# A two-layer attention and mixture-of-experts kernel: barriers between stages removed, tile loops written out, one routing step moved earlier

## The diff under test

It has six parts.

1. `end_phase` and all waits on `phase` are gone. In their place stand waits for single events: SP waits for the scatters of `o_rows` (`s_os`), PE for the tile table, the masked keys, the last eviction or the copied weights, DVE for its weights, ACT for two constants.
2. `pipeline` has no loop: all 39 tiles are written out on every engine.
3. The pair 11 is chosen in step 16 instead of 17 and placed in step 17 instead of the tail. POOL's scatters of pairs 7 and 9 are written earlier, the normalising of pairs 13 and 15 is DVE's (before only 15's was), and DVE does `place` right behind `read_ranks` in every step.
4. `route` gets the tiles' rows from two sums over differences between experts, and tells SP (`rowsT`) as soon as they are there; experts and validity follow behind.
5. Evictions: batches 8 to 11 move from before `route` to behind it, 12 to 15 into the steps 2 to 5 of layer 0's expert stage, one each; `gate_weights` moves into step 6 of both expert stages.
6. ACT runs one gelu of one column after layer 0's attention and one exp after its experts, in buffers nobody reads, and normalises sequence 1 ahead of the first query eviction. Fillers: 34 in place of 12 and 42 in place of 30 in layer 0, 18 in place of 12 in layer 1, and at the start of layer 1's attention 2 in place of 4 and 4.

```
 def pipeline(eng, n, lead, deep, step):
-    trips = (n - lead) // UN
-    for s in range(lead):
-        step(Step(s))
-    with eng.Fori(0, trips) as i:
-        for u in range(UN):
-            step(Step(lead + u, i))
-    for s in range(lead + trips * UN, n + deep):
+    for s in range(n + deep):
         step(Step(s))
...
-        def end_phase(eng):
-            eng.drain().then_inc(phase, 1)
...
         def chosen(s):
+            if s.c >= B:
+                return THIRD if s.c == B else None
             return s.back(6) if live_pair(s.back(6)) else None
         def placed(s):
+            if s.c > B:
+                return THIRD
             return s.back(7) if live_pair(s.back(7)) else None
...
             def load_tiles(l):
-                hear(sp, f"tiles{l}")
+                hear(sp, f"rowsT{l}")
...
-            sp.wait_ge(phase, 8)
+            for r in range(UN):
+                sp.wait_ge(s_os[0][r], 16 * len(range(r, NT, UN)))
             attention()
...  POOL, step
+                    if live_pair(b4) and b4.c < B - 3:
                         S["rs2"].wait(pool, b4)
...
+                    if s.c == B:
+                        placed_rows(FOURTH.back(2))
+                        scatter(FOURTH.back(2), 1)
+                    if s.c == B + 1:
+                        scatter(FOURTH, 1)
...
+                    if s.c == B:
+                        placed_rows(FOURTH)
+                        scatter(FOURTH, 0)
+                    if s.c == B + 1:
+                        placed_rows(THIRD)
+                        scatter(THIRD, 0)
                 def tail():
-                    counted(THIRD)
-                    placed_rows(THIRD)
-                    scatter(THIRD, 0, (0,))
+                    scatter(THIRD, 1)
                     deviations(LAST)
-                    scatter(THIRD, 0, (1,))
-                    scatter(THIRD, 1, (0,))
                     counted(PRIOR)
-                    scatter(THIRD, 1, (1,))
...  POOL, between the stages
                 tail()
-                end_phase(pool)
-                pool.wait_ge(phase, 4 + 8 * l)
                 scatter_tiles(l)
-                if l == 0:
-                    end_phase(pool)
-                    pool.wait_ge(phase, 8)
...  PE
                 def warm_up(s):
-                    if s < 2:
-                        unread(bank[2][:, :], 4)
+                    if s == 0:
+                        unread(bank[2][:, :], 2)
...
+                    if s.c == B:
+                        logits(THIRD, bank[7])
...
                 tail()
+                unread(bank[2 if l == 0 else 4][:, :], 34 if l == 0 else 18)
+                hear(pe, f"tiles{l}")
                 if l == 0:
-                    hear(pe, "kza1_1")
-                unread(bank[4][:, :], 12)
-                end_phase(pe)
-                pe.wait_ge(phase, 4 + 8 * l)
+                    for g in range(3):
+                        hear(pe, f"kza1_{g}")
+                else:
+                    pe.wait_ge(w_copied, 2 * E)
                 pipeline(pe, NT, 8, 2, experts(l))
                 if l == 0:
                     for b in range(8):
                         vals(1, b, bank[3 + b // 4][:, b % 4 * NC * G * HD:])
-                    end_phase(pe)
-                    unread(bank[0][:, :], 30)
-                    pe.wait_ge(phase, 8)
+                    S["oc"].wait(pe, Step(NT - 1))
+                    unread(bank[0][:, :], 42)
...  ACT
+                    if l == 0:
+                        act.activation(preload[:, 0:1], zero_row[:, 0:1], ACT.Gelu_apprx_tanh)
...
                 if l == 0:
-                    end_phase(act)
-                    act.wait_ge(phase, 8)
+                    act.activation(preload[:, 1:2], zero_row[:, 0:1], ACT.Exp)
...  DVE, route
-                link(tt(fE[:, :], cE[:, :], tE[:, :], ALU.subtract))
+                link(dve.scalar_tensor_tensor(dA[:, :], tE[:, :], float(-P), region7[:, :], ALU.mult, ALU.add))
+                link(tt(dB[:, :], region7[:, :], nE[:, :], ALU.subtract))
+                link(tt(dB[:, 0:E - 1], dB[:, 0:E - 1], nE[:, 1:E], ALU.add))
                 link(tt(t8a[:, :, :], inner(iotat[:, :], E), bc3(cE[:, :], NT), ALU.is_ge))
+                link(tt(t8b[:, :, :], t8a[:, :, :], bc3(dA[:, :], NT), ALU.mult))
+                total(t_up[:, :], t8b[:, :, :])
+                link(tt(t8b[:, :, :], t8a[:, :, :], bc3(dB[:, :], NT), ALU.mult))
+                total(t_end[:, :], t8b[:, :, :])
+                link(tt(t_up[:, :], t_up[:, :], first_row[:, :], ALU.add))
+                link(dve.scalar_tensor_tensor(t_row[:, :], t_end[:, :], nE[:, 0:1], t_up[:, :], ALU.add, ALU.min))
+                link(dve.tensor_copy(r_row[:, :], t_row[:, :]))
+                tell(dve, f"rowsT{l}")
                 total(t_e[:, :], t8a[:, :, :])
...  DVE, experts
+                    if l == 0 and 2 <= s.c < 6:
+                        kept_from((s.c + 10,), bank[7][:, (s.c - 2) * NC * G * HD:], B + 4 + s.c - 2)
+                    if s.c == 6:
+                        gate_weights(l)
...  DVE, between the stages
                 tail()
-                if l == 0:
-                    kept_from(range(8, 12), bank[5], B)
                 S = layers[l]
                 S["f4"].wait(dve, LAST)
                 route(l)
                 if l == 0:
-                    kept_from(range(12, B), bank[7], B + 4)
-                gate_weights(l)
-                end_phase(dve)
-                dve.wait_ge(phase, 4 + 8 * l)
+                    kept_from(range(8, 12), bank[5], B)
...
```

More of the change, by code:

```diff
@@ L1465, in tail @@
                     choose(PRIOR)
-                    S["rs2"].wait(dve, LAST)
-                    for j in range(2):
-                        dve.tensor_scalar(xfa[:, LAST.c - 1 + j, 0:D], x[:, seq(LAST.back(1 - j))], fmv[:, j, 0:1],
-                                          frs[:, j, 1:2], ALU.subtract, ALU.mult).then_inc(S["f2"].sem, 1)
+                    normalised(LAST)
                     read_ranks(PRIOR)
```

87 lines of the change are left out of this document (47 added, 40 removed).

## What the kernel has to compute

```
x = x + tanh(g_xattn[0]) * xattn0(layernorm(x), ctx)     # 16 heads of 8
x = x + tanh(g_ffn[0])   * moe0(layernorm(x))
x = x + tanh(g_xattn[1]) * xattn1(layernorm(x), ctx, ctx)
x = x + tanh(g_ffn[1])   * moe1(layernorm(x))

def moe0(t):                       # moe1: relu, biases, its own LayerNorm at the end
    p = softmax(t @ gate_w)        # 8 experts
    w, i = top_k(p, 2); w = w / sum(w)
    h = gelu(t @ w1[e])            # 128 -> 512
    return sum over the 2 experts of w * (h @ w2[e])   # 512 -> 128
```

## The kernel as it stood

| what | us |
|---|---|
| runs, median | 483.57 |
| profiled execution | 483.31 |
| its span in the trace | 481.5 |
| PE busy | 392.5 (81%) |
| DVE busy | 334.6 (69%) |
| POOL busy | 233.4 (48%) |
| ACT busy | 213.5 (44%) |

### Its profile

The page is one execution under the profiler, slowest core; times in us unless marked ns, Lnnn a source line. Parts: engine busy times, 40 slices in busy tenths (PEclk is TensorE's granted clock), DMA queues, the critical chain, the costliest instruction groups (busy, mean ns, idle before and its releaser), DMA issues.

```text
span 481.5 us, 17026 instructions
## 1 busy us (share of the span) xinstructions
PE 392.5 (81%) x5380; PEld 307.2 (64%) x5416; DVE 334.6 (69%) x1259; ACT 213.5 (44%) x608; POOL 233.4 (48%) x370
## 2 busy tenths in 40 slices
PE   8699999998749999999489988898849999998000
PEld 4356666665529999996146665565738999998000
DVE  4568888888665666667349899988763666666592
ACT  3445444443614444440144544454434666666022
POOL 7213356658723455453203347776751444445266
PEclk9789999999668999999669999999886999999555
DMA  6967000001111222220300001001311222221611
GB/s 188 304 183 233 3 15 25 26 25 37 52 45 48 68 68 70 66 67 26 85 14 23 25 24 37 24 26 31 88 48 39 72 65 66 66 62 49 172 46 54
DMA packets 38674, 32.08 MB, mean 67 GB/s; under 512 B 6984, under 2 KB 32245, under 8 KB 38613
## 3 DMA queue, kind: packets, MB, share of 16 engines
q1 hardware_dynamic: 34069, 21.86, 16.8%
q0 software_dynamic: 4544, 9.41, 6.1%
HBM read 20.26 MB, written 10.99 MB: 65 GB/s over the span
## 4 chain that ended last, share of the span: by engine, by line
PE 50%; DVE 18%; POOL 11%; issue 10%; DMA 4%; ACT 3%; POOLq 1%; ACTq 1%; SPq 0%; DVEq 0%
PE bank L707 45%; DVE mx L1332 7%; POOL xg_rows L584 5%; PE bank L710 5%; DVE room L1400 2%; DVE x L1317 1%; DMA o_rows<-room,ids 1%; ACT room L1190 1%; POOLq L341 1%; POOL wa L684 1%; DVE mxp L1341 1%; DMA xg_rows<-xfa,slots 1%; ACTq L1187 1%; DMA room<-xg_rows 1%; DVE stats L1300 1%
## 5 line engine op out<-in xcount | busy, mean ns | idle before, releaser
L657 POOL DMA_INDIRECT o_rows<-room,ids x78 | 77.2, 989 | 99.8 <-DVE room L1565 49.3
L707 PE MATMUL bank<-room 128*128 128x128 f32 x624 | 87.4, 285 | 2.5 <-ACT room L1190 2.0
L707 PE MATMUL bank<-wa,room 128*128 x624 | 84.3, 279 | 0.2 <-ACT room L1185 0.2
L707 PEld LDWEIGHTS bank<-room 128*128 128x128 f32 x624 | 79.3, 199 | 5.6 <-ACT room L1190 3.2
L707 PEld LDWEIGHTS bank<-wa,room 128*128 128x128 f32 x624 | 77.5, 195 | 0.8 <-issue 0.7
L584 POOL DMA_INDIRECT xg_rows<-xfa,slots x64 | 64.4, 1007 | 19.9 <-issue 19.6
L1332 DVE TENSOR_REDUCE mx<-bank 128x4 f32<-128x324 f32 x128 | 54.3, 487 | 22.8 <-PE bank L707 22.3
L1103 ACT ACTIVATE room<-bank 128x384 f32<-128x384 f32 x128 | 52.4, 496 | 26.1 <-PE bank L707 26.1
L1539 DVE COPY room<-wa 128x512 f32 x78 | 33.3, 427 | 42.9 <-issue 33.3
L1058 ACT ACTIVATE room<-bank 128x128 f32<-128x128 f32 (+1 forms) x110 | 31.1, 282 | 63.8 <-PE bank L710 63.8
L1190 ACT ACTIVATE room<-bank,b_cols 128x128 f32<-128x128 f32 x156 | 44.5, 368 | 29.4 <-PE bank L707 29.0
(11 more groups left out here) (192 smaller groups left out, 667.6 us busy)
## 6 DMA issues: line engine op xcount, KB each, us to landing
room<-xg_rows SPq DMA_DIRECT2D x78, 65.5 KB, 1.8
wa<-in_L_ffn_w SPq DMA_DIRECT2D x1, 2048.0 KB, 10.3
wb<-in_L_ffn_W SPq DMA_DIRECT2D x1, 2048.0 KB, 16.8
ob<-o_rows SPq DMA_DIRECT2D x32, 64.0 KB, 1.9
wb<-o_rows SPq DMA_DIRECT2D x6, 256.0 KB, 4.6
o_rows<-room,ids POOLq DMA_INDIRECT x78, 2.3
x<-in_x SPq DMA_DIRECT2D x4, 256.0 KB, 4.7
xg_rows<-xfa,slots POOLq DMA_INDIRECT x64
```

Source lines behind the costliest of these rows:

```text
L657: pool.indirect_dma_start(out=o_dram[l], in_=o_sb[t.slot(UN)][:, :], in_offset=None, out_offset=bass.IndirectOffsetOnAxis(ap=ids[t.slot(UN ...
L707: return pe.matmul(out_, lhsT, rhs, start=start, stop=stop)
```

## On the chip

Run time went down by 3.1%.

| what | us |
|---|---|
| changed kernel, median of 4 runs (466.62 to 469.04) | 467.15 |
| kernel before, beside it, median of 4 (480.08 to 483.91) | 482.98 |
| ratio, 95% interval | 0.969 (0.964 to 0.974) |
| profiled execution of the changed kernel, its span | 469.04, 467.3 |

A forecast was written before the change was run, and what follows sets the result against it. TensorE was taken to wait at the three attention/expert borders, with PE alone the chain inside expert stages. Gains 3.7 - 0.4 + 1.3 + 4.0 + 7.0 + 5.1 = 20.7 us off 483.31 gave 462.6; range 456.5 to 471.5.

The forecast's parts named there:

- Layer 0's experts' start, 3.7: Border from layer 0's attention to experts: third tile's first multiplication at 143.55 instead of 147.27, 3.7 us gained.
- Evictions in the expert steps, -0.4: DVE in the expert steps: four evictions and `gate_weights` moved there lose 0.4 us, bounds 0 and 0.9.
- The loops, 1.3 + 4.0: Expert tiles: seven loop trips removed per layer gain 1.3 us in layer 0 and 4.0 in layer 1.
- where tiles are written out, the third follows the second in 1.89: Expert tiles: the written-out pace of 1.89 us per tile, used to price each loop trip.
- Layer 0's experts to layer 1's attention, 7.0: Second border and layer 1's attention start: 7.0 us gained, bounds 4.7 (clock low) and 8.9 (clock high).
- The border alone, 2.0: Layer 0's experts to layer 1's attention: without POOL's drain DVE starts at 228.0, the border gaining 2.0 us.
- Layer 1's experts' start, 5.1: Border from layer 1's attention to experts: third tile's multiplication at 363.3 instead of 368.46, 5.1 us gained, bounds 2.1 and 5.4.
- the clock stood high: Before layer 1's experts: 18 fillers of 0.214 us run where the clock stood high, ending near 357.5; tile turned at 359.2.
- the first rival: All three borders: TensorE stays at its low clock level; about half its price gives 467, case put at 469; chance 0.17.
- The rival that ends slower, straight code that starves: Written-out expert tiles: a stall at each of 56 tiles; at 0.45 us each the time is 493; chance 0.04.
- barriers were not waited for: Borders: loads, evictions and table keep them in place, leaving about 4 us gained, 479 to 480; chance 0.04.
- the choice eats POOL's gain: Attention tails: DVE's earlier choice delays the last pair, both tails gaining nothing; price 4.4 us, time 467; chance 0.10.

The follow-up runs named there:

- e6: Changed kernel with the old numbers of filler matmuls (12, 30, 12 at the borders; 4 and 4 in layer 1's attention); median 470.63 us.
- e5: Changed kernel without ACT's two early activations that load the gelu and exp tables ahead; median 468.81 us.
- e3: Changed kernel with pair 11 chosen and placed as before, old scatter order, pair 13 normalised on POOL again; early row numbers stay; median 474.18 us.
- e9: Changed kernel with the tile table computed in the old order and SP told at its end; median 467.31 us.
- e10: Changed kernel with the evictions and the gate's weights back at their old places, none in the expert steps; median 469.22 us.
- e1: Changed kernel with the hardware loop of the tiles put back, nothing else differing; median 469.82 us.
- e8: Kernel before the change with only the tile loop written out; median 479.21 us, ratio to before 0.992 to 0.998.
- e4: Changed kernel with one barrier put back, between layer 0's experts and layer 1's attention; median 476.02 us.
- e0: The changed kernel itself run again, unedited, as the measure for the other runs; median 467.36 us, profile span 464.6.
- e7: Changed kernel with row numbers late in the steps, border fillers 31, 51, 27, and more fillers in the attention starts; median 463.95 us.
- e11: As e7, but with 28, 45 and 26 border fillers in place of 31, 51 and 27; median 463.69 us.
- e2: Changed kernel with DVE making a pair's row numbers at the end of steps 8, 10, 12 and 14 again; median 464.77 us.

## Looking back

### Why the prediction was right, and where it was not

467.15 lies in the range of 456.5 to 471.5, 4.6 above the forecast of 462.6. The way it went and most of its places were foreseen; two terms were too large, and one loss was not in the sum. By its steps:

- **Layer 0's experts' start, 3.7:** 3.99 and 4.38. Right, and as reasoned: PE is bound by the fillers (first turn at 140.34, predicted 139.5), and 3.1 of the 4.0 lie behind the turn, in the clock (e6) and the table load (e5). The choice ahead of the maxima costs 0.94 and not 1.45 (e3); scatters go back to back. Of its other parts the tile table carries nothing (e9), and for the moved evictions no gain could be told (e10).
- **Evictions in the expert steps, -0.4:** right in size for layer 0, 0.32 at tile 8, and e10 separates it. It is `gate_weights` that costs and not the four evictions; layer 1, where `gate_weights` moved as well, pays 0.43, which the sum left out.
- **The loops, 1.3 + 4.0: the largest wrong term.** 1.1 + 1.7 in the first profile, 0.6 + 2.5 by e1, nothing + 3.4 by e8. The price per trip was read rightly; the step that failed is "where tiles are written out, the third follows the second in 1.89", taken from eight tiles and carried to thirty-nine. Longer straight code has its own stalls, of 0.2 to 0.4 us at a few tiles, and layer 1 has the wait at tile 17 besides. The lower bound I gave, 3.0 for layer 1, did not reach this, although the text named the reason. In layer 0 some 1.1 of the 1.8 us over the pace are the trips, but writing the loop out alone gives nothing back there: e8 has as much over the pace without a loop. The Trainium skill, page "Runtime: NRT & Kernel Launch", section "Instruction fetch mechanics", has sequential fetching mostly hidden: the trace agrees for most tiles, and at the others a packet of the instruction queue lies ahead of each stall (e1 above).
- **Layer 0's experts to layer 1's attention, 7.0:** 5.8 with the clock low, 9.2 with it high (above the upper bound of 8.9), 7.0 between them. Which of the two an execution gets was not foreseen, so the nearness of 7.0 is in part luck. The border alone, 2.0, was 1.3 and 1.9 against the kernel before, but by another wait: the sum had DVE's evictions end last, and the load did, at 3.2 to 3.3 us in place of 1.95. e4 shows that with everything else changed the barrier would cost 4 to 5 at the border itself.
- **Layer 1's experts' start, 5.1:** 3.6 and 2.8. POOL's part was right (first turn 2.3 us earlier behind maxima 14, 2.8 in e0, predicted 2.1; e3 gives it 2.9). The step that failed is "the clock stood high": 18 fillers end 2.1 and 2.6 us before the data, and the clock falls at 350.6 and 346.3. In e5, e7 and e11, where PE came straight from them or had more of them, it held, and from the first turn to tile 3's it takes 4.7 us against 5.6 and 6.9. This is the first rival in part: at this border in both profiles of the changed kernel, and at the one before in one of the two.
- **What the sum left out, -2.7** (2.3 from maxima 3 to 14 of layer 0 and 0.4 in layer 1; 2.4 in e0)**:** the row numbers ahead of an eviction that PE waits for. I counted part 3 in the tail and not in the steps before it; e2 gives it back in layer 0. It was to be seen in the diff: `place` moved ahead of `values_kept`, with the logits of PE behind that.

The rival that ends slower, straight code that starves, is answered by e1 and e8: there are such stalls, but up to 5 in a stage and not one per tile. That barriers were not waited for is answered by e4, that the choice eats POOL's gain by e3.

### What to carry to other kernels

When an instruction moves in a repeated step, look at what stands behind it in its queue in every step, not only at the end it was moved for: 0.44 us in four steps cost more here than the new tile table brought (e9). The price of a loop's turn is not what one gets back by writing it out: straight code of that length has stalls of its own, and only an experiment on the old kernel gave the figure (2.2 and not 5.3). Fillers are worth what they hold of the clock, so their number should reach the moment when the data is there, and each too many costs 0.21. At the start of layer 1's experts the clock fell in every profile in which they ended 1.6 us or more ahead of it, and held where it was 0.3 or less; at the start of layer 1's attention the length of the wait did not decide, and one profile is not enough to judge a number of fillers.

### What was not expected of the hardware

- A drain of POOL behind its indirect DMAs takes 3.26 us in one program and 5.88 in another, both after the last landing.
- The same program holds the clock in one execution and loses it in another; that makes 2.7 us between the two profiles of the changed kernel. TensorE had waited 1.28 us where it held and 1.87 where it fell, but in other kernels it held behind 1.92 (e2) and fell behind 0.91 (e10) and 1.51 (e9).
- The landing of the last scatter in layer 0 took 1.2 us more in eight of the fourteen kernels (from its start to SP's load 4.1 to 4.6 us; 3.1 in before, e3, e6, e7, e8 and e11). The first load of `o_rows` took 2.9 to 3.7 us in the eleven kernels without a barrier ahead of it, and 1.9 in before, e4 and e8. In every stretch of either kind that took longer a packet of 16 KB of the instruction queue q8 starts and in none of the others, in all fourteen profiles. That it is the cause was not shown, since no run moves the packets alone.
